# Reordering the last projections and the first row maxima ahead of two attention stages

**Profile.** One profiled execution on the slowest core, in us unless ns is written; L12 is line 12 of the kernel. 1 busy time (PEld: TensorE's weight loads), 2 busy tenths in 40 slices (PEclk: granted clock), 3 DMA queues, 4 the chain that ended last, 5 costly groups with the idle time before them and its releaser, 6 DMA issues.

```text
span 1455.3 us, 24801 instructions
## 1 busy us (share of the span) xinstructions
PE 1329.2 (91%) x9528; PEld 804.1 (55%) x9528; DVE 1004.7 (69%) x1295; ACT 874.8 (60%) x1625; POOL 630.7 (43%) x1001
## 2 busy tenths in 40 slices
PE   6977799999999998588998799999999999999798
PEld 5866653444444444464665698864444444445598
DVE  6666266999999995427454653588999999992522
ACT  3425535888888886233231734527888888887442
POOL 3544314644444545341113541655846565565120
PEclk9889976999999999889999899999999999999999
DMA  7010532564454431200000000443434344431101
GB/s 269 1 4 11 161 122 68 121 150 102 90 128 110 116 81 41 75 0 1 1 0 1 29 1 29 149 151 80 101 94 101 94 122 111 118 87 34 42 16 44
DMA packets 77305, 111.13 MB, mean 76 GB/s; under 512 B 21588, under 2 KB 51030, under 8 KB 76790
## 3 DMA queue, kind: packets, MB, share of 16 engines
q0 software_dynamic: 31968, 51.42, 16.8%
q1 hardware_dynamic: 44500, 57.29, 12.1%
q10 hardware_dynamic: 720, 0.83, 0.2%
HBM read 77.09 MB, written 27.66 MB: 72 GB/s over the span
## 4 chain that ended last, share of the span: by engine, by line
PE 82%; DVE 5%; DMA 3%; issue 3%; POOL 3%; ACT 3%; SPq 0%; POOLq 0%; ACTq 0%; DVEq 0%
PE PS L965 22%; PE PS L1190 21%; PE PS L451 9%; PE PS L452 8%; PE PS L453 8%; PE PS L1494 3%; PE PS L450 3%; PE PS L1173 2%; PE PS L584 1%; PE PS L405 1%; PE PS L1536 1%; PE PS L1180 1%; DMA arena_r<-pqk 1%; POOL hT_r L430 1%; DMA wA<-in_w_l 1%
## 5 line engine op out<-in xcount | busy, mean ns | idle before, releaser
L1137 DVE TENSOR_REDUCE nmx<-PS 128x1 f32<-128x1024 f32 x512 | 624.4, 1223 | 64.9 <-PE PS L965 46.3
L1253 ACT ACTIVATE arena<-PS 128x512 f32<-128x512 f32 x1024 | 555.9, 595 | 129.0 <-PE PS L1173 129.0
L965 PE MATMUL PS<-arena_r 49*128 49x512 f32 x1024 | 382.9, 455 | 11.6 <-DMA arena_r<-pqk 4.1
L1173 PE MATMUL PS<-arena_r 51*128 51x512 f32 x1024 | 383.6, 455 | 0.0
L1190 PE MATMUL PS<-arena,Vc 128*32 128x256 f32 x4096 | 349.1, 413 | 2.4
L965 PEld LDWEIGHTS PS<-arena_r 49*128 49x128 f32 x1024 | 159.8, 190 | 210.0 <-issue 191.4
L1190 PEld LDWEIGHTS PS<-arena,Vc 128*32 128x32 f32 x4096 | 114.5, 149 | 175.5 <-ACT arena L1253 138.3
L1173 PEld LDWEIGHTS PS<-arena_r 51*128 51x128 f32 x1024 | 158.8, 189 | 10.6 <-ACT arena L1253 9.1
L1067 POOL DMA_DIRECT2D arena_r<-pqk x256 | 129.5, 506 | 7.1 <-issue 7.1
L1069 POOL DMA_DIRECT2D arena_r<-pqk x256 | 126.7, 495 | 3.1 <-PE PS L1173 1.7
L430 POOL TENSOR_TENSOR hT_r<-hT,hT_r 128x512 fp32r<-128x512 f32 x48 | 62.7, 1310 | 143.8 <-ACT hT_r L422 142.9
(11 more groups left out here) (197 smaller groups left out, 2212.0 us busy)
## 6 DMA issues: line engine op xcount, KB each, us to landing
arena_r<-pqk POOLq DMA_DIRECT2D x256, 128.0 KB, 3.0
pqk<-arena_r SPq DMA_DIRECT2D x32, 512.0 KB, 3.1
arena_r<-pqk POOLq DMA_DIRECT2D x256, 64.0 KB, 3.0
od<-OE SPq DMA_DIRECT2D x64, 128.0 KB
Vc<-arena SPq DMA_DIRECT2D x64, 64.0 KB, 1.8
aux<-od SPq DMA_DIRECT2D x16, 256.0 KB
aux<-rd SPq DMA_DIRECT2D x16, 256.0 KB
X<-in_x SPq DMA_DIRECT2D x4, 512.0 KB, 6.5
```

The lines of the kernel that those rows point to most:

```text
L965: last = nc.tensor.matmul(bank(max_bank(g) + half), QS_r[0:MAX_ROWS, s, t * P:(t + 1) * P], KS_r[0:MAX_ROWS, s, half * CW:(half + 1) * CW] ...
L1137: nc.vector.tensor_reduce(nmx[:, g // TT % 4, g % TT:g % TT + 1], bank2(max_bank(g)), AX.X, ALU.max, negate=True).then_inc(S["max_used"], 1)
L1173: nc.tensor.matmul(bank(b), KS_r[rows_, s, t * P:(t + 1) * P], QS_r[rows_, s, half * CW:(half + 1) * CW], start=True, stop=True).then_inc( ...
L1253: nc.scalar.activation(PT[:, u % 4, half * CW:(half + 1) * CW], bank(item % RING), ACT.Exp, scale=HEADS[L]["scale"]).then_inc(S["ring_used ...
```

**Starting point.**

| | before |
|---|---|
| time, median of 3 runs | 1454.75 us (1451.71 to 1466.29) |
| profiled execution, its own time | 1457.14 us |
| profiled execution, span of the trace | 1455.3 us |
| PE (TensorE) busy | 1329.2 us (91%) |
| DVE (VectorE) busy | 1004.7 us (69%) |
| ACT (ScalarE) busy | 874.8 us (60%) |
| POOL (GpSimd) busy | 630.7 us (43%) |
| chain that ended last | PE 82%, DVE 5%, DMA 3%, issue 3%, POOL 3%, ACT 3% |
| max reductions on DVE, 512 | 624.4 us, 1223 ns each |
| mean granted TensorE clock | 0.95 |

**Task.**

```python
# l1
energy = jnp.einsum('bhqd,bhkd->bhqk', q, k)
att = jax.nn.softmax(energy, axis=-1) / D ** 0.5
out = jnp.einsum('bhqk,bhkd->bhqd', att, v)
...
# l3: q and k are turned by the rotary embedding first
scores = jnp.einsum('bhqd,bhkd->bhqk', q, k) / np.sqrt(HD).astype(np.float32)
scores = jnp.where(attn_mask[:, None, None, :], scores, -jnp.inf)
attn = jax.nn.softmax(scores, axis=-1)
out = jnp.einsum('bhqk,bhkd->bhqd', attn, v)
```

**Patch.** Before the last chunk's pieces, TensorE now makes the V rows of the last two chunks (8 tiles) with one max each (0 to 7); the last 4 pieces follow with maxima 8 to 11, and the turn of head 0's maxima stands behind the second of them. EARLY goes from 4 to 12, so that maxima 0 to 11 all use one pair of PSUM banks (6 and 7), and only later ones alternate between two pairs. In l1 all pieces but the last 4 rotate over four banks in place of two. GpSimd sends the first two stacks before the last chunk's work in l1, the exponent's first stack and the first row of maxima sooner in both. ScalarE runs a one-column Exp and copies the V rows ahead of the last pieces. `pe_turn`, `act_turned`, `split_max` and `max_row` are the former inner functions moved out; their old texts are left out below.

```diff
--- before.py
+++ after.py
@@ -60,7 +60,7 @@
 RING = 3
 LEAD = 14
 TURN = 3
-EARLY = 4
+EARLY = 12
 TILES = TT * B * H
 ITEMS = 2 * TILES + NH
 
@@ -180,6 +180,7 @@
         shift = sb("shift", [P, NT])
         mhalf = sb("mhalf", [P, NT])
         nmx = sb("nmx", [P, 4, TT])
+        warm = sb("warm", [P, 1])
         zeros8 = sb("zeros8", [P, 8])
         msplit_r = sb("msplit", [P, 2, 16], F32R)
         mrow = sb("mrow", [16, 4, P])
@@ -894,6 +895,13 @@
                 if c == 0:
                     continue
                 d = c - 1
+                if d == NC - 1:
+
+                    for n in range(CT * (d - 1), CT * (d + 1)):
+                        if n == CT * d:
+                            h_ready(pe, SITE[L], d)
+                        pe_value_rows(pe, L, n)
+                        pe_max(pe, L, n - CT * (d - 1))
                 h_ready(pe, SITE[L], d)
                 if d == 0 and L == "l1":
                     pe.wait_ge(S["l0_y"], NT // 2)
@@ -916,7 +924,9 @@
                                            k == 0, k == CC - 1)
                     last.then_inc(S["qkp"], 1)
                     if d == NC - 1:
-                        pe_max(pe, L, j)
+                        pe_max(pe, L, 2 * CT + j)
+                        if j == 1:
+                            pe_turn(pe, L, 0, 0)
                 if d < NC - 2:
                     for n in range(CT * d, CT * d + CT):
                         pe_value_rows(pe, L, n)
@@ -942,7 +952,7 @@
         def piece_bank(L, i):
 
             if L == "l1":
-                return 4 + i % 2
+                return 4 + i % (2 if i >= NQK - 2 * CC else 4)
             return 4 if i >= NQK - 2 * CC else 4 + 2 * (i % 2)
 
         def max_bank(g):
@@ -971,6 +981,21 @@
             pe_max_ready(pe, L, g)
             for half in range(2):
                 pe_max_half(L, g, half)
+
+        def pe_turn(pe, L, e, b):
+
+            if e == 0:
+                if L == "l1":
+                    pe.wait_ge(S["consts"], 1)
+                pe.wait_ge(*at("h", SITE[L], 2 * NC))
+            pe.wait_ge(*at("max_split", L, e + 1))
+            nc.tensor.transpose(PS[0:16, b, 0:P], msplit_r[:, e % 2, :].bitcast(F32), ident[:, :]
+                                ).then_inc(S["ring_full"], 1)
+
+        def act_turned(act, L, e):
+            item = RING_AT["turn", e]
+            act.wait_ge(*at("ring_full", L, item + 1))
+            nc.scalar.copy(mrow[:, e % 4, :], PS[0:16, item % RING, 0:P]).then_inc(S["ring_used"], 1)
 
         def piece(i):
 
@@ -1038,6 +1063,22 @@
                 pool.dma_start(arena_r[ROW_MASK::GROUP, Q4:2 * Q4], ins["zeros"].to_broadcast([2, Q4])
                                ).then_inc(S["ones"], 16)
 
+        def split_max(pool, L, e):
+            pool.wait_ge(*at("max_used", L, TT * (e + 1)))
+            if e >= 2:
+                pool.wait_ge(*at("ring_full", L, RING_AT["turn", e - 2] + 1))
+            nc.gpsimd.tensor_tensor(msplit_r[:, e % 2, 0:8], nmx[:, e % 4, :], zeros8[:, :],
+                                    ALU.add).then_inc(S["max_hi"], 1)
+            pool.wait_ge(*at("max_hi", L, e + 1))
+            nc.gpsimd.tensor_tensor(msplit_r[:, e % 2, 8:16], nmx[:, e % 4, :], msplit_r[:, e % 2, 0:8].bitcast(F32),
+                                    ALU.subtract).then_inc(S["max_split"], 1)
+
+        def max_row(pool, L, e):
+            pool.wait_ge(*at("ring_used", L, RING_AT["turn", e] + 1))
+            top = GROUP + ROW_MAX
+            pool.dma_start(QS_r[top:top + 2, e % LDS, :].rearrange("p (t c) -> p t c", t=TT),
+                           mrow[:, e % 4, :]).then_inc(S[f"max_row_{e % LDS}"], 16)
+
         def max_stack(pool, L, e):
 
             s = e % LDS
@@ -1078,25 +1119,33 @@
             if prepare:
                 prepare()
             for c in range(NC):
+                if c == NC - 1 and not HEADS[L]["rope"]:
+                    for e in range(2):
+                        max_stack(pool, L, e)
                 norm_low(pool, SITE[L], c)
                 if c + 2 < NC:
                     norm_rstd(pool, SITE[L], c + 2)
                 if HEADS[L]["rope"] and c:
                     for i in range(2 * CC * (c - 1), 2 * CC * c):
                         pool_low(pool, L, i)
-                        if c == NC - 1 and i == 2 * CC * (c - 1):
-                            max_stack(pool, L, 0)
+                        e = i - 2 * CC * (NC - 2)
+                        if 0 <= e < 2:
+                            max_stack(pool, L, e)
+                        if e == 2:
+                            exp_stack(pool, L, 0)
                 if c == 1:
                     constant_rows(pool, L)
             if HEADS[L]["rope"]:
-                for i in range(2 * CC * (NC - 1), NQK):
-                    pool_low(pool, L, i)
-                    if i == 2 * CC * (NC - 1):
-                        max_stack(pool, L, 1)
+                for j in range(2 * CC):
+                    pool_low(pool, L, 2 * CC * (NC - 1) + j)
+                    if j == 0:
+                        split_max(pool, L, 0)
+                    if j == 1:
+                        max_row(pool, L, 0)
             else:
-                for e in range(2):
-                    max_stack(pool, L, e)
-            exp_stack(pool, L, 0)
+                exp_stack(pool, L, 0)
+                split_max(pool, L, 0)
+                max_row(pool, L, 0)
 
         def act_qkv(act, L):
             for c in range(2):
@@ -1104,15 +1153,22 @@
             for c in range(NC + 1):
                 if c < NC:
                     norm_modulate(act, SITE[L], c)
+                if c == NC:
+                    if L == "l1":
+                        act.wait_ge(S["consts"], 1)
+
+                    nc.scalar.activation(warm[:, :], zeros8[:, 0:1], ACT.Exp)
+                    for d in range(NC - 2, NC):
+                        act_values(act, L, d)
                 if c:
                     for j in range(2 * CC):
                         act_high(act, L, 2 * CC * (c - 1) + j)
+                        if c == NC and j == 1:
+                            act_turned(act, L, 0)
                 if 0 < c < NC - 1:
                     act_values(act, L, c - 1)
                 if c + 2 < NC:
                     act_apply(act, SITE[L], X, c + 2)
-            for d in range(NC - 2, NC):
-                act_values(act, L, d)
 
         def act_values(act, L, d):
             b = d // CPB
@@ -1124,13 +1180,16 @@
 
         def dve_qkv(dve, L):
             for d in range(NC):
+                if d == NC - 1:
+                    for g in range(2 * CT):
+                        dve_max(dve, L, g)
                 for j in range(2 * CC):
                     if HEADS[L]["rope"]:
                         dve_rope(dve, L, 2 * CC * d + j)
                     else:
                         dve_low(dve, L, 2 * CC * d + j)
                     if d == NC - 1:
-                        dve_max(dve, L, j)
+                        dve_max(dve, L, 2 * CT + j)
 
         def dve_max(dve, L, g):
             dve.wait_ge(*at("max_scores", L, g + 1))
@@ -1173,11 +1232,6 @@
                 nc.tensor.matmul(bank(b), KS_r[rows_, s, t * P:(t + 1) * P],
                                  QS_r[rows_, s, half * CW:(half + 1) * CW],
                                  start=True, stop=True).then_inc(S["ring_full"], 1)
-
...
             def values(u):
                 e, t = u // TT, u % TT
@@ -1195,13 +1249,7 @@
                 pe.wait_ge(S["consts"], 1)
             pe.wait_ge(*at(PIECE_READ[L], L, NQK))
             for g in range(EARLY, LEAD):
-                n = CT * (NC - 2) + g - EARLY
-                if n < NT:
-                    pe_value_rows(pe, L, n)
                 pe_max(pe, L, g)
-                if g == TT + 1:
-                    pe.wait_ge(*at("h", SITE[L], 2 * NC))
-                    turn(0)
             pe.wait_ge(*at("v", L, 2 * NC))
             for u in range(TILES):
                 e, t = u // TT, u % TT
@@ -1220,25 +1268,19 @@
                         pe_max_half(L, g, half)
                     score_half(u, half, b)
                 if t == TURN and e + 1 < NH:
-                    turn(e + 1)
+                    pe_turn(pe, L, e + 1, ring_bank(RING_AT["turn", e + 1]))
                 if u >= 2:
                     values(u - 2)
             values(TILES - 2)
             values(TILES - 1)
 
         def act_heads(act, L):
...
             def out_copy(e):
                 act.wait_ge(*at("values", L, TT * (e + 1)))
                 if e >= 2:
                     act.wait_ge(*at(f"stored_{e % 2}", L, 16 * (e // 2)))
                 nc.scalar.copy(OE[:, e % 2, :], PS[:, 3, 0:256]).then_inc(S["out_used"], 1)
 
-            turned(0)
             for u in range(TILES):
                 e, t = u // TT, u % TT
                 for half in range(2):
@@ -1255,7 +1297,7 @@
                     if t == 1 and half == 1 and e:
```

(6 more changed lines are left out.)

**Effect.** Run time went up by 0.75%.

| | before | after |
|---|---|---|
| time, median of 20 runs each | 1458.12 us (1442.60 to 1473.21) | 1466.17 us (1455.66 to 1480.56) |
| ratio to before, 95% interval | | 1.0075 [1.0048, 1.0102] |
| profiled execution, its own time | 1457.14 us | 1460.57 us |
| span of that trace | 1455.3 us | 1458.8 us |

The change makes the kernel slower, by 0.75% or some 11 us by the ratio. Executions that a disturbance had lengthened are left out of every ratio, but not of the medians. The time of one kernel moves by 2% from execution to execution and goes with its mean granted clock: over the 18 executions after that count the clock was 0.937, over 26 of before, timed beside the first four experiments, 0.950. One trace is therefore read for where work lies, and the ratios for what it is worth.

A forecast was written before the change was run, and what follows sets the result against it. TensorE was taken to bound both attention stages. In l1 10 us off plus 12 us from the clock make 22 off; l3 puts 4 to 6 us on; the sum, 17 us off, gives 1438 us, range 1424 to 1452.

The forecast's parts named there:

- 22 us off in l1: l1, path to the third score tile: 10 us off from shorter waits and pieces, 12 us more if the clock stays up.
- 4 to 6 us on in l3: l3's entry: V tiles slow by 2 us, last pieces end right before the scores, third stack sent late; 4 to 6 us on.
- one pair of banks slows each V tile by 0.3 us: V tiles: one bank pair ends the overlap of a max with the reduction before it, about 0.3 us each for eight tiles.
- 2.4 and 2: Cost of slower V tiles with one pair of banks: 2.4 us on in l1, 2 us on in l3.
- TensorE no longer pauses in l1 and the clock stays up, 12 us off: l1's first scores: without TensorE pauses the granted clock stays up instead of 0.50 until about 245 us; 12 us off.
- four banks and earlier stacks take 2.8 us off in l1: l1, before the scores: four banks and earlier stacks fill the 2.76 us wait for the first stack; 2.8 us off.
- the row of maxima, the stacks and the table in time take 4 us off in l1: l1, before the third score tile: row of maxima, stacks and table are there in time; some 4 us off.
- the forecast 2.4 us or so: l1's last four pieces: about 2.4 us each in place of 4.0, estimated from half of 4.0 plus waits; 6 us off.
- in l3 the pieces alternate every 4.53 us whichever comes first: l3's last pieces: product and rotation alternate every 4.53 us in either order; no gain or loss was given for this.
- the third stack, sent behind the last piece's low part, costs something: l3, before the third score tile: a late third stack adds time, within the 4 to 6 us put on for l3.
- The forecast's own rival: Clock falls in l1 all the same; l3 runs 30 us at half clock, 12 us on: 1462 us; no chance of its own.
- the band within 1%: Whole kernel: time within 1% of before, chance 0.41; faster by over 1% had 0.54, slower by over 1% 0.05.

The follow-up runs named there:

- the first four experiments: New order in l1 alone 0.9946, in l3 alone 1.0123; changed kernel with two bank pairs 1.0008, with l3's third stack sooner 1.0005, all against before.

**Why the prediction was wrong.**

Forecast were 1438 us, from 22 us off in l1 and 4 to 6 us on in l3. Measured were 1466 us against 1458, slower by 0.75%. (A max tile is called by its number; the V stretch is the new run of eight V tiles with max 0 to 7.) With the new order in l1 alone the kernel is 0.54% faster, some 8 us; with it in l3 alone it is 1.23% slower, some 18 us. **The main cause is l3's entry: the V tiles with their maxima ahead of the last pieces run TensorE at the lower clock, and the third stack, sent behind the last low part, stops it once more, with the clock low behind that stop.** Against the forecast, l1 gained 14 us too little (8 in place of 22) and l3 lost 13 us too much (18 in place of 5); as far as the traces tell, the step that failed in both is TensorE's clock: in l1 it was to stay up, and in l3 the sum had no price for it. With V rows one tile ahead of their max and two pairs of banks in both stages, and an earlier first stack in l3, the kernel goes from 1.0075 of before to 0.9962; with the third stack sent ahead of the last low parts too it goes to 0.9921 (1440 us), close to the forecast.

How l3's stage, from its first rotation of Q to a given max reduction, took its time in one trace each:

| kernel | to max 11 | max 11 to 32 | to the last |
|---|---|---|---|
| before | 72.8 us | 29.6 us | 395.5 us |
| after | 85.6 us | 38.5 us | 417.0 us |
| after, third stack sooner | 85.4 us | 29.3 us | 408.0 us |
| after, V rows ahead | 76.6 us | 36.7 us | 406.1 us |
| both | 75.4 us | 30.0 us | 398.3 us |

Of the 21.5 us lost, 12.8 lie before max 11 and 8.9 between max 11 and max 32; after that nothing is lost. With the V rows ahead the first loss falls to 3.8 us, and with the third stack sooner the second is gone. One trace alone doesn't settle the second: with the new order in l1 alone, and so the old one in l3, the trace took 40.9 us from max 11 to max 32. What settles it is the time: sending the third stack sooner took the ratio to before from 1.0075 [1.0048, 1.0102] to 1.0005 [0.9970, 1.0041].

Point by point:

- That one pair of banks slows each V tile by 0.3 us: right at full clock only. The first tiles in l1 took 2.05 us in place of 1.69. The step that failed is that the tiles were priced at full clock. TensorE was granted 0.50 (1.2 GHz) within three tiles of the first max in l1, and in l3 at the first max itself, behind a wait of 1.35 us for the first stack; a tile then took 2.94 us. The stretch from max 0 to max 7 took 18.4 us in l1 and 20.2 us in l3, where seven tiles of 1.69 us make 11.8. That is 6.6 and 8.4 us on, not 2.4 and 2.
- That TensorE no longer pauses in l1 and the clock stays up, 12 us off: the condition did not hold. The longest pause of TensorE in l1 in the 20 us ahead of the fall was 0.64 us, at the first max; the forecast counted single long waits only. Which pause counts stays open: with two pairs of banks for max 0 to 7 the stop in each tile was gone, and the clock fell all the same; with the V rows one tile ahead as well it held, though l3 kept one pause of 0.91 us. The Trainium skill, page "TensorE: Matmul & The Clock Gate", section "A second HAM failure mode: psum-queue depth-cycling", tells of a kernel in which TensorE's short idle times between groups of matmuls, as PSUM banks come round, make the clock go down and up. The changed kernel's trace agrees in that the fall to 0.50 in l1 came after stops of 0.64 us and less; that the banks are the cause it doesn't show.
- The 12 us themselves were read off one execution. At l1's first scores the clock stood at 0.50 for 34.1 us in it, but for 13.7 us in the trace with the new order in l3 alone, where l1 had the old order too; max 11 to max 32 took 40.4 and 32.2 us. With the new order in l1 the clock fell there as well in every trace, for 10.2 to 41.0 us.
- That four banks and earlier stacks take 2.8 us off in l1: too small. From l1's first low part to the twelfth it took 35.3 us before, and 33.7 us with the new order in l3 alone, but 21.9 us in all six kernels that have the new order in l1. Of its parts only the four banks reach there. So l1 gains some 13 us there and gives a part of it back in its V stretch.
- That the row of maxima, the stacks and the table in time take 4 us off in l1: too much. From max 11 to max 16 it took 7.3 us before and 6.3 us after, 1 us off. And the pieces took the forecast 2.4 us or so only where the clock was up: in the trace with the new order in l1 alone they took 4.0 us, as before.
- That in l3 the pieces alternate every 4.53 us whichever comes first: the period held (4.52 us), but not the sum. Before, the first of the four products ran while VectorE still rotated the chunk ahead of it, before max 0, and three periods were left (13.1 us from max 0 to max 3). Now all four stand between max 7 and max 11, 20.0 us.
- That the third stack, sent behind the last piece's low part, costs something: right, and mis-sized. It was one of two things put at 2 to 4 us together; the wait was 5.02 us, and with the pace behind it, at 0.50 and 0.59 until about 1008 us, the whole cost 9 to 10 us: sending it sooner took the kernel from 1.0075 to 1.0005.
- The forecast's own rival, the clock falling in l1 all the same and again in l3, at 1462 us, is nearer to what happened than its likeliest case, and the measured 0.75% lies in the band within 1%, which was given 0.41.

**What to carry to other kernels.**

When an order is changed so that a wait goes, look for what waits in the new order at every step, not only for the largest gaps: a single buffer between two engines of about equal length (here some 1.3 us of V products against a 1.22 us reduction) lengthens each tile, from 1.69 to 2.05 us, and the lower clock that came with the new order cost more than that (2.94 us a tile). A second buffer alone didn't keep the clock; with the producer one tile ahead of the first dependent one as well, it held. And when work moves to just ahead of a consumer, see what GpSimd, in its own order, still has in front of the transfer that the consumer needs.

**What the runs showed of the hardware that wasn't expected.**

The granted clock stays low while TensorE is fully busy. Windows of the kernel before had 0.50 with TensorE busy 10.00 of 10 us from 220 to 240 us, and the kernel after the same from 950 to 960 us; in the kernel before it came back at some 245 us amid the same tiles. How long it stays varies between executions of one order: at l1's first scores it was low for 34.1 us with the old order in one trace and for 13.7 us in another, and after the first scores of l3 the old order ran max 11 to max 32 in 29.6 us in one trace and in 40.9 us in that of the new order in l1 alone. The spread of one kernel's time goes with it: 26 executions of the kernel before ran from 1445.5 us at a mean clock of 0.962 to 1466.9 us at 0.942. It also fits l1's gain, which was 19.4 us in one pair of traces and 8 us by the ratios. What the clock answers to, and why it went back up when it did, stays open.
